# Layer transposes moved from TensorE to block loads through DRAM, attention one turn later

## The edit

The transposed half of the Gram blocks, the row of norms and the turned K now go out to DRAM and come back: by block loads with a transpose inside the blocks on VectorE, or, for the norms, by a broadcast load. GpSimd adds the two halves and takes over the low halves of x and K. Gram blocks come first in a turn, and the attention and layer norm of a pair come one turn later, behind the Gram blocks of the next. The residual is loaded into the buffer of the output itself.

```diff
-FULL = ("v0", "r0", "v1", "r1", "v2", "h0", "v3",
-        "k0", "l0", "h1", "k1", "l2", "k2", "l1", "k3", "l3", "g0", "g2", "g1", "g3")
+VALUES = ("v0", "v1", "v2", "v3")
+ATTEND = ("k0", "k1", "k2", "k3")
+BEGIN = VALUES + ("l0", "l2", "l1", "l3", "g0", "g2", "g1", "g3")
+FULL = ATTEND + BEGIN
+SHORT = ATTEND + VALUES
...
+def turned_blocks(out, quarter):
+    return out.rearrange("(i b) (t q a) -> q b t i a", b=BLOCK, q=P // BLOCK, a=BLOCK)[quarter]
...
 def _(sp):
+            def swap_half(u, b):
+                sp.wait_ge(half_ready, 2 * (BC * u + NC * (b + 1)))
+                sp.dma_start(half_dram[b].rearrange("(c p) f -> p c f", p=P),
+                             half[:, NC * b:NC * (b + 1)].rearrange("p c g f -> p c (g f)")).then_inc(half_out, 16)
+                sp.wait_ge(rn_ready, B * u + b + 1)
+                sp.dma_start(rn_dram[b].rearrange("(p c) -> p c", p=P),
+                             rn[:, NC * b:NC * (b + 1)]).then_inc(rn_out, 16)
+                sp.wait_ge(half_out, 16 * (B * u + b + 1))
+                for quarter in range(P // BLOCK):
+                    of = slice(BLOCK * quarter, BLOCK * (quarter + 1))
+                    sp.dma_start(halfT[of, b].rearrange("p g c (i a) -> p (g c) i a", a=BLOCK),
+                                 turned_blocks(half_dram[b], quarter)).then_inc(halfT_loaded, 16)
+                sp.wait_ge(rn_out, 16 * (B * u + b + 1))
+                sp.dma_start(rows[:, b], rn_dram[b].partition_broadcast(P)).then_inc(rows_loaded, 16)
+            def swap_kernel(u, b):
+                sp.wait_ge(k_ready, BC * u + NC * (b + 1))
+                sp.dma_start(k_dram[b].rearrange("(c p) f -> p c f", p=P),
+                             t_l[:, NC * b:NC * (b + 1)]).then_inc(k_out, 16)
+                sp.wait_ge(k_out, 16 * (B * u + b + 1))
...
+            def step(u, previous, pair, following, names, layer):
+                if previous is not None:
+                    swap_kernel(u - 1, 1)
+                for b in range(B):
+                    swap_half(u, b)
+                if previous is not None:
+                    for b in range(B):
+                        store(u - 1, previous, b)
+                    sp.wait_ge(y_stored, START + 16 * B * u)
+                sp.dma_start(s[:], pair_rows(pair)).then_inc(xres_loaded, 16)
+                if following is not None:
+                    sp.wait_ge(xT_ready, ND * u + 2 * ND)
+                    operands.load_blocks(sp, following)
+                swap_kernel(u, 0)
...
 def _(pool):
+            def whole_gram(u, b):
+                pool.wait_ge(halfT_ready, NC * (B * u + b + 1))
+                for c in range(NC):
+                    i = NC * b + c
+                    nc.gpsimd.tensor_tensor(half[:, i], half[:, i], halfT[:, b, :, c], ALU.add).then_inc(gram_whole, 1)
+            def turn(u, par, names, layer, ahead):
+                if before:
+                    kernel_low(u - 1, 1)
+                norms(u, 0)
+                norms(u, 1)
+                if ahead:
+                    x_low(u + 1, 1 - par, 0)
+                if before:
+                    row_scales(u - 1, 0)
+                    row_scales(u - 1, 1)
+                if ahead:
+                    for t in range(1, ND):
+                        x_low(u + 1, 1 - par, t)
+                whole_gram(u, 0)
+                whole_gram(u, 1)
+                kernel_low(u, 0)
...
 def _(dve):
+            def kernel_transposed(u, b):
+                dve.wait_ge(kT_loaded, BLOCK_LOADS * (B * u + b + 1))
+                whole = kT[:, b].rearrange("p m f -> p (m f)")
+                nc.vector.transpose(whole, whole).then_inc(kT_raw, 1)
...
+                if before:
+                    kernel_transposed(u - 1, 1)
                 diagonals(0, 0)
                 diagonals(0, 1)
                 squares(0)
                 diagonals(1, 0)
                 diagonals(1, 1)
                 squares(1)
+                x_transposes(0)
+                if before:
+                    attended(u - 1, 0, order)
+                    attended(u - 1, 1, order)
+                x_transposes(1)
+                lows("v0")
+                x_transposes(2, 3)
+                lows("v1")
+                half_transposed(0)
+                lows("v2")
+                half_transposed(1)
+                scaled_adjacency(0)
+                lows("v3")
                 cosines(0)
                 gaussians(0)
...
+                lows("l0")
+                normalisers(0)
+                combine(0)
                 lows("l2")
+                scaled_adjacency(1)
                 lows("l1")
+                cosines(1)
+                gaussians(1)
+                lows("l3", "o0", "o1", "o2", "o3")
+                normalisers(1)
                 lows("g0")
+                combine(1)
                 lows("g2")
+                kernel_transposed(u, 0)
+                lows("g1", "g3")
...
 def _(pe):
+            def attend(before, b, order):
+                pe.wait_ge(kT_ready, B * before + b + 1)
+                for i in range(NC * b, NC * (b + 1)):
+                    c = i - NC * b
+                    product(order, f"k{i}", lambda h, m: kT2[:, h, b, m, c * P:(c + 1) * P],
+                            lambda h, m: v2[:, h, NC * b + m], range(NC))
...
-                column_norms(0)
-                add_transposed(0)
-                values(1)
-                column_norms(1)
-                add_transposed(1)
...
+                first_half_grams()
+                for i in range(NC, BC):
+                    for k in LATEST:
+                        half_gram(i, k)
+                if names is not BEGIN:
+                    for b in range(B):
+                        attend(u - 1, b, order)
+                for i in range(BC):
+                    values(i)
...
+                projections("l0", "l2")
+                projections("l1", "l3")
                 projections("g0", "g2", "g1", "g3")
```

More of the change, by code:

```diff
@@ L827, in kernel_similarity_layers @@
         half = sb("half", [P, BC, 2, C])
-        x_res = sb("x_res", [P, BC, D])
+        halfT = sb("halfT", [P, B, 2, NC, C])
+        kT = sb("kT", [P, B, NC, C])
+        rows = sb("rows", [P, B, C])
         s = sb("s", [P, BC, D])
-        picked = sb("picked", [P, 2, BC, P])
-        adj_r = sb("adj_r", [P, BC, C])
         t_l = sb("t_l", [P, BC, C])
@@ L879, in kernel_similarity_layers @@
         nsq_ready = sem("nsq_ready")
-        gbias_ready = sem("gbias_ready")
         half_ready = sem("half_ready")
+        half_out = sem("half_out")
+        halfT_loaded = sem("halfT_loaded")
+        halfT_ready = sem("halfT_ready")
         gram_whole = sem("gram_whole")
+        rn_out = sem("rn_out")
+        rows_loaded = sem("rows_loaded")
+        k_out = sem("k_out")
+        kT_loaded = sem("kT_loaded")
+        kT_raw = sem("kT_raw")
+        kT_hi = sem("kT_hi")
+        kT_ready = sem("kT_ready")
         adjr_ready = sem("adjr_ready")
@@ L904, in order_of, with last_order @@
         def order_of(u, names, layer):
-            return Order(names, len(OPENING) + len(FULL) * u + layer * (len(TURNOVER) - len(FULL)),
+            before = 0 if names is BEGIN else len(FULL) * u - len(ATTEND) + layer * (len(TURNOVER) - len(FULL))
+            return Order(names, len(OPENING) + before,
                          halves(OPENING) + halves(FULL) * u + layer * (halves(TURNOVER) - halves(FULL)))
+        def last_order():
+            shorter = len(FULL) - len(SHORT)
+            return Order(ATTEND, len(OPENING) + len(FULL) * LAYERS * PAIRS - len(ATTEND) - shorter
+                         + (LAYERS - 1) * (len(TURNOVER) - len(FULL)), 0)
         FIRST = Order(OPENING, 0, 0)
@@ L914, in pairs @@
                 more = layer < LAYERS - 1
-                with hinted_loop(nc, engine, layer * PAIRS // 2, (layer + 1) * PAIRS // 2 - 1) as two:
+                if layer == 0:
+                    turn(0, 0, BEGIN, layer, True)
+                    turn(1, 1, FULL, layer, True)
+                with hinted_loop(nc, engine, layer * PAIRS // 2 + (layer == 0), (layer + 1) * PAIRS // 2 - 1) as two:
                     turn(2 * two, 0, FULL, layer, True)
                     turn(2 * two + 1, 1, FULL, layer, True)
-                turn((layer + 1) * PAIRS - 2, 0, FULL, layer, more)
+                turn((layer + 1) * PAIRS - 2, 0, FULL, layer, True)
                 turn((layer + 1) * PAIRS - 1, 1, TURNOVER if more else SHORT, layer, more)
@@ new lines, in swap_kernel @@
+            def swap_kernel(u, b):
[3 more added lines that the diff above has]
+                sp.wait_ge(k_out, 16 * (B * u + b + 1))
+                for quarter in range(P // BLOCK):
+                    of = slice(BLOCK * quarter, BLOCK * (quarter + 1))
+                    sp.dma_start(kT[of, b].rearrange("p m (i a) -> p m i a", a=BLOCK),
+                                 turned_blocks(k_dram[b], quarter)).then_inc(kT_loaded, 16)
```

(150 more changed lines are left out.)

161 lines of the change are left out of this document (34 added, 127 removed).

## The program it belongs to

```python
def layer(h, mask, W_lang, W_grav, W_V, W_O, gate, log_sigma):      # mask is adj, 256 x 256
    z_l, z_g, v = h @ W_lang.T, h @ W_grav.T, h @ W_V.T
    zn = z_l / max(norm(z_l), 1e-8)
    A_l = max(zn @ zn.T, 0) * not_eye
    sq = sum(z_g * z_g)
    d2 = max(sq + sq.T - 2 * z_g @ z_g.T, 0)
    A_g = exp(-d2 / (2 * sigma * sigma)) * not_eye
    K = w_l * row_norm(A_l * mask) + (1 - w_l) * row_norm(A_g * mask)
    return (K @ v) @ W_O.T
x = layernorm(x + layer(x, ...))
```

## Baseline

| | |
|---|---|
| median of 3 runs | 1925.93 us |
| the profiled execution, its span | 1926.23 us, 1924.4 us |
| TensorE (PE) busy | 1884.8 us, 98% |
| VectorE (DVE), ScalarE (ACT), GpSimd (POOL) busy | 74%, 48%, 24% |
| the same from 480 to 1880 us (1400 us) | PE 1395.89, DVE 1003.85, ACT 575.61, POOL 96.74 us |
| DMA share from 480 to 1880 us | 0.29, at 73 GB/s |
| GpSimd, 128x512 subtraction (L318) | 1295 ns |
| granted clock | 0.997 |

### One profiled run, no edit

The page is one execution under the profiler, slowest core; times in us unless marked ns, Lnnn a source line. Parts: engine busy times, 40 slices in busy tenths (PEclk is TensorE's granted clock), DMA queues, the critical chain, the costliest instruction groups (busy, mean ns, idle before and its releaser), DMA issues.

```text
span 1924.4 us, 32995 instructions
## 1 busy us (share of the span) xinstructions
PE 1884.8 (98%) x9944; PEld 1599.3 (83%) x9944; DVE 1428.9 (74%) x4312; ACT 932.8 (48%) x1914; POOL 463.1 (24%) x493
## 2 busy tenths in 40 slices
PE   6999999999999999999999999999999999999998
PEld 5999999997788888888888888788888888888886
DVE  6888888886577777777777776577777777677775
ACT  4777777775344344444444443344344444443443
POOL 4878787885000000000000000000000000000000
PEclk9999999999999999999999999999999999999999
DMA  2333333345332222223322222332222223322211
GB/s 88 101 110 114 115 112 117 109 146 165 101 76 65 65 65 76 65 76 88 84 68 65 65 67 66 100 76 65 65 65 76 65 76 88 84 68 65 65 45 66
DMA packets 330165, 160.77 MB, mean 84 GB/s; under 512 B 267883, under 2 KB 268651, under 8 KB 330124
## 3 DMA queue, kind: packets, MB, share of 16 engines
q1 hardware_dynamic: 330124, 160.26, 29.8%
HBM read 109.91 MB, written 50.33 MB: 83 GB/s over the span
## 4 chain that ended last, share of the span: by engine, by line
issue 69%; POOL 5%; POOLq 0%; ACT 0%; ACTq 0%
POOL l_rstd L980 2%; POOL l_rn L976 2%; POOL l_nmr L982 0%; POOLq L972 0%; POOLq L979 0%; POOLq L981 0%; POOLq L975 0%; ACT l_s L1054 0%; ACTq L806 0%; POOL l_expo L969 0%; POOL l_unread L971 0%; POOLq L132 0%
## 5 line engine op out<-in xcount | busy, mean ns | idle before, releaser
L1359 PE MATMUL l_ring<-l_wvo,l_xT 128*128 128x512 f32 x1536 | 379.2, 396 | 0.0
L989 ACT ACTIVATE l_uT<-l_ring 128x512 fp32r<-128x512 f32 x256 | 152.6, 596 | 368.0 <-PE l_ring L1405 368.0
L1359 PEld LDWEIGHTS l_ring<-l_wvo,l_xT 128*128 128x128 f32 x1536 | 281.3, 188 | 54.2
L1100 DVE TENSOR_TENSOR l_uT<-l_ring,l_uT 128x512 fp32r<-128x512 f32 x256 | 176.4, 689 | 146.8 <-ACT l_uT L989 146.8
L1434 PE MATMUL wide<-l_uT,l_xT 128*128 128x512 f32 x1024 | 237.3, 389 | 0.0
L1434 PEld LDWEIGHTS wide<-l_uT,l_xT 128*128 128x128 f32 x1024 | 192.2, 188 | 39.9
L980 POOL TENSOR_TENSOR l_rstd<-l_ve,l_expo 128x2 f32<-128x2 f32 x64 | 44.1, 689 | 741.6 <-DVE l_nmean L1285 741.6
L1359 PE MATMUL l_ring<-l_v,l_kT 128*128 128x512 f32 x768 | 198.9, 394 | 0.4 <-DVE l_kT L1100 0.4
L668 PE MATMUL wide<-a_y,a_e 128*128 128x258 f32 x1536 | 193.8, 285 | 0.5 <-POOL a_e L318 0.5
L989 ACT ACTIVATE l_v<-l_ring 128x512 fp32r<-128x512 f32 x128 | 76.6, 598 | 238.1 <-PE l_ring L1359 238.1
L668 PEld LDWEIGHTS wide<-a_y,a_e 128*128 128x128 f32 x1536 | 189.3, 191 | 0.7 <-POOL a_e L318 0.7
(11 more groups left out here) (150 smaller groups left out, 3405.1 us busy)
## 6 DMA issues: line engine op xcount, KB each, us to landing
l_x_tr<-out_x SPq DMA_DIRECT2D x128, 256.0 KB, 4.7
l_x_res<-out_x SPq DMA_DIRECT2D x32, 1024.0 KB, 5.5
out_x<-l_s SPq DMA_DIRECT2D x64, 512.0 KB, 2.8
a_x_in<-in_x SPq DMA_DIRECT2D x32, 512.0 KB, 3.3
a_x_res<-in_x SPq DMA_DIRECT2D x32, 512.0 KB, 4.2
out_x<-a_yout SPq DMA_DIRECT2D x32, 512.0 KB, 2.8
l_stage_a<-in_wl SPq DMA_DIRECT2D x2, 1024.0 KB, 6.0
l_stage_b<-in_wg SPq DMA_DIRECT2D x2, 1024.0 KB, 8.4
```

Source lines behind the costliest of these rows:

```text
L989: nc.scalar.activation(target(name, par)[HI], ring[:, order.bank(name)], ACT.Copy).then_inc(hi_ready, 1)
L1100: nc.vector.tensor_tensor(lo, ring[:, order.bank(name)], hi.bitcast(F32), ALU.subtract).then_inc(ring_free, 1)
L1359: ins = nc.tensor.matmul(ring[:, bank], lhs(l, k), rhs(r, k), start=(n == 0), stop=(n == 3 * len(ks) - 1))
```

## Timing with the edit

Slower: a run takes 13.4% more time than it did.

The kernel after takes 2185.95 us (median of 4 runs, 2178.81 to 2189.51), the kernel before 1926.05 us: ratio 1.1344, 95% interval 1.1314 to 1.1374. It is slower by 260 us. From the first Gram block of the first turn to that of the last pass 1597.98 us (519.62 to 2117.60), before 1367.94 us (522.97 to 1890.91): 230 us of the loss lie there, 7.4 us for each of 31 turns. The rest is at the end.

A forecast was written before the change was run, and what follows sets the result against it. TensorE was taken to bound the kernel where the change acts. About 100 us saved on transposes and 18 us added at the end gave about 1844 us; some 8 us for VectorE stalls made 1852 us, range 1835 to 1895.

The forecast's parts named there:

- The gain: Layer stage: transposes and switches around them leave TensorE's path, some 3.2 us a turn, 32 turns, about 100 us.
- The step that failed: Layer stage: transposes are replaced by transfers and work on engines with room; DMA is three tenths busy.
- GpSimd's 13 us a turn: Layer stage: GpSimd gains ten 128x512 tiles a turn at 1.3 us, 13 us in a turn of 40 us.
- four for four: Layer stage: VectorE exchanges four subtractions for as many transposes in a turn.
- 12 us of trip against 16 us of TensorE work: Layer stage: a kernel matrix's store, load, transpose and split take some 12 us, with about 16 us of TensorE work between.
- The strongest way to the other side: Layer stage: loads queue in SyncE's stream, VectorE waits holding banks, TensorE waits 3 us a turn; about 1945 us.
- The chance of 0.10: Whole kernel: the chance given to its being slower by over 0.2%.
- The end: After the last Gram block: two round trips have nothing to hide behind, about 18 us more.

The follow-up runs named there:

- the quicker rearrangement: Kernel after, with ScalarE issuing the block loads of x and SyncE storing both batches' half blocks before loading them back: 1914.24 us, ratio 0.9923 to the kernel before.

## Afterwards

### Why the prediction was wrong

The forecast was 1852 us, faster; the measured time is 2186 us, slower by 13%.

- **The main cause is SyncE's single stream of transfers.** Each turn of the changed kernel gives SyncE four round trips through DRAM, and two short ones for the norms, on top of its loads and stores. It issues them one by one and waits for each store to land before it issues the loads back. A turn of it, read from the trace at 1411.80 us, takes 52.4 us, of which 25.6 are issues and 20.6 waits for landings; TensorE's work is 40.1 us. With the same bytes and the same engine work, moving the four loads of x to ScalarE's queue gave back 143 us, sending both batches' half blocks out before loading them back gave 164 us, and both gave 272 us (1914.24 us), more than the whole loss of 260 us.

- **The gain was sized rightly.** The prediction took about 100 us for the removed transposes, from a turn of 43.08 us and 176 matmuls of 0.227 us. With the round trips of the half blocks and of K left out a turn took 40.11 us with no wait, 3.0 us less, and the kernel 1848.79 us. The forecast's 1852 us is near the time of a kernel whose round trips cost nothing.

- **The step that failed: that the transfers and the added work go to engines with room.** For VectorE, ScalarE and GpSimd it was true, as the run without round trips shows; GpSimd's 13 us a turn were right (878.0 less 463.1 us busy, over 32 turns). VectorE gave up six subtractions for six transposes a turn and not four for four, and kept up all the same. For the DMA engines it was nearly true: their share of a turn was 0.54 in the slow kernel and 0.71 in the quicker rearrangement. SyncE, which must issue and wait, was not counted at all. The profile's page has no busy row for it, and the trace before showed its price, 7.27 us of SyncE's time for the four block loads of 1 MB:

```profile
1330.09 7.27 SPq L88 DMA_DIRECT2D l_x_tr<-out_x  x4
```

At that rate 1.5 MB more is 11 us, and five landings at 2.8 us (the store before) are 14 us: an estimate of over 32 us of a turn of 40 before the plain issues are added. In the turn read from the changed kernel the block loads took 19.4 us, the other issues 6.2, the five landings 20.6, one wait for an engine 4.4 and short gaps 1.9. The landings are what the rows before did not show: over the stage SyncE came to load the half blocks back 7.5 us (median) after the second store of a turn, which stands behind the other batch's block loads, and 2.8 us after the first.

- **A round trip was costed as if it started when its data was ready.** The forecast gave K 12 us of trip against 16 us of TensorE work, and did not say of which batch. In the run without round trips 15.3 us do lie between the finished K of batch 0 (1343.86) and its attention (1359.14). But VectorE comes to transpose it 7.5 us after it is finished (1351.31), ahead of two subtractions that free banks. In the changed kernel it was ready at 1453.15, found SyncE issuing the loads of x until 1457.55, and was transposed at 1465.62.

- **The strongest way to the other side was named and priced too low.** It was this very chain: loads queued in one stream, VectorE waiting in order, banks held, TensorE waiting 3 us a turn, 1945 us. The waits were 8.1 us in a turn of 51.8 us: 5.3 us at this place, and 2.8 us for values that VectorE reached late because it waited for the half blocks, which the forecast did not name. A further 3.6 us came from slower matmuls behind them: the granted clock read 0.52 after a wait of 2.83 us and averaged 0.82 after one of 4.99 us. That part was missing altogether. The chance of 0.10 did not fit a stream whose load had not been added up.

- **VectorE's wait is where the loss showed, not what caused it.** Over the stage 165.1 us of TensorE's waits stand at the Gram blocks, for VectorE's subtractions. With VectorE's wait for K moved behind them these fell to 6.5 us, but others grew and the kernel still took 2113.26 us. The place of the wait is worth 73 us, then, while SyncE is late. With SyncE relieved by both changes of its stream, the same move changed nothing (1914.24 and 1911.28 us).

- **The end was sized too small, and by the wrong reason.** The forecast added 18 us for two round trips with nothing to hide behind. From the end of the last Gram block to the end of the span it grew from 26.1 to 57.0 us, 31 us. But with the round trips left out it is already 46.6 us (1800.33 to 1846.9), 20.5 us more than before: the attention of the turn before and all four values stand there (16.3 us), TensorE then waits 13.58 us, and the last attention takes 8.04 us where that of the turn before took 5.60. Of the 31 us, then, the round trips are 10.4, which the forecast priced at 18, and the new order is 20.5, which it put at nothing.

The Trainium skill, in DMA: Bandwidth & Descriptors, section Issuing engines are not separate DMA queues, says that issuing from several engines saves only the time on the sequencer, "which is usually small relative to the DMA itself". The first half agrees: the same 16 engines moved the same bytes. The second is not so here: in one turn of the changed kernel four block loads held SyncE 7.48 us, 1.87 us each, and they land 5.3 us after issue (median). The shortest issue of such a load took 0.60 us, which is small beside that.

What stays open: why the move of VectorE's wait alone shortened the landings of the half-block stores by 35 us; how much of the 143 us is SyncE's time and how much the other start of the loads of x; what holds an issue longer than 0.60 us; and which wait sets the last 1 us of a turn (41.1 against 40.1 us) with both changes of SyncE's stream. A separate buffer for the residual, which would take SyncE's wait of 5.16 us for the stores of s out of the turn, was not tried.

### What to carry to other kernels

When work moves from a compute engine to round trips through DRAM, add up the issuing engine's turn as one would any engine's: the time of each issue, plus each wait for a landing that stands in its program order, against the turn of the engine that bounds the kernel. Issue the stores of all independent trips before the first wait, and give loads that nobody needs soon to another queue. The time of an issue is itself no constant, so read more than one. An engine that waits in order is often only the place where a late transfer shows, and moving that wait moves the loss: look at when the transfer was issued.

### What was not expected of the hardware

The time to issue the same block load varies tenfold. Over the run one of 256 KB held SyncE 0.60 to 6.67 us (median 1.34), one of 128 KB 0.56 to 3.90 us (0.67), one of 64 KB 0.56 to 1.69 us (0.63), while a plain load of 1 MB took 0.40 us; in the turn where the four loads of x took 7.48 us the first took 0.66 us and the second 3.49 us. No run separates what holds the long ones.

The DMA engines were busy for 0.71 of a turn at 157 GB/s with both changes of SyncE's stream, and TensorE then waited 0.77 us of it; at 0.54 it had waited 8.12 us.

A stall of 2.5 to 5 us costs more than its own length: the same 28 Gram matmuls took 6.64 us behind a wait of 0.46 us, 7.96 us behind 4.99 (granted clock 0.82 on average), and 8.24 us behind a wait of 2.54 us (the run with both stores first). The longer of the two waits did not cost more.
